# Two layers on eight cores: the first FFN's outputs joined on VectorE, and normed rows kept transposed in DRAM

**Profile.** One profiled execution on the slowest core, in us unless ns is written; L12 is line 12 of the kernel. 1 busy time (PEld: TensorE's weight loads), 2 busy tenths in 40 slices (PEclk: granted clock), 3 DMA queues, 4 the chain that ended last, 5 costly groups with the idle time before them and its releaser, 6 DMA issues.

```text
span 2102.9 us, 22209 instructions; the slowest of 8 cores (2043.3 to 2102.9 us)
## 1 busy us (share of the span) xinstructions
PE 1246.4 (59%) x5795; PEld 558.8 (27%) x5795; DVE 1327.9 (63%) x1820; ACT 647.6 (31%) x1052; POOL 480.6 (23%) x338
## 2 busy tenths in 40 slices
PE   0155445445513658877668867833527889885428
PEld 0022122122201323333233333311203334342113
DVE  5799999999742647765667667530537544445663
ACT  1223323332211213322333333221324444444540
POOL 2122222222210213323222233241340000002226
PEclk9976777677756869998878988976759999998769
DMA  9656766666785795765533232269852544547357
GB/s 183 149 135 165 185 181 176 164 185 178 138 135 155 124 149 94 144 113 129 126 94 93 73 109 74 58 193 264 218 194 71 129 125 123 136 118 264 121 160 257
DMA packets 344365, 309.26 MB, mean 147 GB/s; under 512 B 276636, under 2 KB 282156, under 8 KB 342900
## 3 DMA queue, kind: packets, MB, share of 16 engines
q1 hardware_dynamic: 317604, 209.25, 40.1%
q0 software_dynamic: 15408, 78.15, 16.1%
q10 hardware_dynamic: 11232, 20.45, 3.1%
HBM read 193.84 MB, written 104.86 MB: 142 GB/s over the span
## 4 chain that ended last, share of the span: by engine, by line
DVE 28%; PE 27%; issue 17%; DMA 9%; SPq 6%; ACT 5%; POOL 5%; ACTq 1%; another core or an unknown queue 1%; DVEq 1%; POOLq 0%
PE pp L1455 6%; DVE uam L850 5%; DVE ubuf L865 5%; PE pp L1409 5%; PE pp L1335 4%; PE pp L1337 4%; PE pp L1351 4%; SPq L452 3%; DMA zT<-xn_d 3%; PE pp L1486 3%; DVE uam L856 3%; DVE ubig L868 2%; DVE qss L903 2%; POOL s_b L1145 2%; POOL s_b L1142 2%
## 5 line engine op out<-in xcount | busy, mean ns | idle before, releaser
L1136 POOL TENSOR_TENSOR ubig<-ubig,usc 128x1024 bf16<-128x1024 bf16 (+1 forms) x136 | 250.9, 1845 | 1040.6 <-DVE ubig L868 1040.6
L1335 PE MATMUL pp<-wgT,xqT 128*128 128x512 bf16 (+1 forms) x816 | 313.0, 391 | 167.5 <-DVE ubuf L845 112.6
L1337 PE MATMUL pp<-wuT,xqT 128*128 128x512 bf16 (+1 forms) x816 | 310.9, 389 | 0.0
L1409 PE MATMUL pp<-xn1T,wim 128*128 128x512 bf16 (+1 forms) x896 | 214.1, 398 | 121.2 <-ACT slg L722 83.4
L529 ACT ACTIVATE ubig<-ubuf 128x1024 bf16<-128x1024 f32 (+1 forms) x136 | 138.4, 1018 | 424.4 <-DVE ubuf L858 345.1
L1263 PE MATMUL pp<-bias,sel 65*128 65x512 bf16 x102 | 45.9, 450 | 318.1 <-DVE qn_bf L916 234.6
L850 DVE TENSOR_REDUCE uam<-ubuf 128x64 f32<-128x1024 f32 (+1 forms) x136 | 158.6, 1166 | 83.7 <-ACT ubuf L620 30.1
L1351 PE MATMUL pp<-wdT,hqT 128*128 128x512 bf16 x748 | 182.8, 401 | 26.9 <-ACT g_t L636 17.8
L865 DVE SCALAR_TENSOR_TENSOR ubuf<-ubig,ubuf 128x1024 f32<-128x1024 bf16 (+1 forms) x136 | 159.0, 1169 | 33.5 <-ACT ubig L529 33.5
L868 DVE SCALAR_TENSOR_TENSOR ubig<-ubig,ubuf 128x1024 bf16<-128x1024 bf16 (+1 forms) x136 | 159.9, 1176 | 14.8 <-DVE ubuf L865 0.9
L858 DVE TENSOR_TENSOR ubuf<-ubuf,uam 128x1024 f32<-128x1024 f32 (+1 forms) x136 | 159.9, 1176 | 14.5 <-DVE uam L856 0.5
(11 more groups left out here) (183 smaller groups left out, 1907.6 us busy)
## 6 DMA issues: line engine op xcount, KB each, us to landing
ys_d<-ysh ACTq DMA_DIRECT2D x78, 256.0 KB, 2.9
xbuf<-xin SPq DMA_DIRECT2D x34, 512.0 KB, 4.6
weE_d<-WeE POOLq DMA_DIRECT2D x32, 512.0 KB, 6.4
wec<-weE_d POOLq DMA_DIRECT2D x8, 2048.0 KB
ubuf<-wg_nat SPq DMA_DIRECT2D x22, 512.0 KB, 3.8
ubuf<-wu_nat SPq DMA_DIRECT2D x22, 512.0 KB, 3.3
xs_d<-wq_sb SPq DMA_DIRECT2D x13, 768.0 KB, 5.1
s_scr<-s_t SPq DMA_DIRECT2D x17, 512.0 KB, 3.5
```

The source lines that it names most:

```text
L1136: e.tensor_tensor(out=out, in0=out, in1=each16(usc[r], nb), op=ALU.mult).then_inc(sm("u_full"), 1)
L1335: e.matmul(pp[2 * (s % 3)][:, 0:n], lhs, wgT[:, IFF * k + o:IFF * k + o + n], start=(k == 0), stop=(k == KC - 1))
L1337: ins = e.matmul(pp[2 * (s % 3) + 1][:, 0:n], lhs, wuT[:, IFF * k + o:IFF * k + o + n], start=(k == 0), stop=(k == KC - 1))
L1409: ins = e.matmul(pp[bank][:, 0:gn], wim[q % 4][:, 128 * c:128 * (c + 1)], xn1T[:, TP * c + go:TP * c + go + gn], start=(c == 0), stop=(c = ...
```

**Old kernel.**

| | before |
|---|---|
| time, median of 3 runs | 2101.66 us (2084.71 to 2139.57) |
| profiled execution, its own time | 2104.63 us |
| its span on the slowest core | 2102.9 us (other cores from 2043.3) |
| TensorE busy | 1246.4 us, 59% |
| VectorE busy | 1327.9 us, 63% |
| ScalarE busy | 647.6 us, 31% |
| GpSimd busy | 480.6 us, 23% |
| DMA | 309.26 MB, mean 147 GB/s |

**Task.**

```python
x = L0_attn_x
# layer 0
xn = _layernorm(x)
s = _L0_attn_ref(xn, ...)                  # linear projections, 16 heads
g = _silu(_L0_ffn_ref(xn, w_gate, w_up, w_down))
x = x + s * g
# layer 1
xn = _layernorm(x)
s = _L1_attn_ref(xn, ...)                  # convolution, gated scan, output projection
g = _silu(_L1_ffn_ref(xn, We, be, Wg, bg)) # 8 experts, top 2
x = x + s * g

def _L0_ffn_ref(x, w_gate, w_up, w_down):  # fp4_linear: both operands rounded to FP4 in blocks of 16
    gate = fp4_linear(x, w_gate)
    y = fp4_linear(x, w_up)
    h = jax.nn.silu(gate) * y
    return fp4_linear(h, w_down)

# of layer 1's FFN, the routing:
gates = jax.nn.softmax(x_flat @ Wg + bg, axis=-1)
topk_gates, topk_idx = jax.lax.top_k(gates, K)
```

**Patch.** VectorE's program now holds x1_out (the product with g and the sum with x), behind the third H unit of a tile, and GpSimd's no longer. The statistics follow it there, their last step and the norm come one and two units into the next tile. xb1 and zT have two buffers, xr has one. Each zT tile is also stored to DRAM as xn1T_d, and behind the FFN the first 13 tiles of xn1T come from it in four plain loads (group_load); only the last four are transposed from xn1_d. The router's product of a tile comes one tile later, that of the last four reads xn1T. The wdT transposes are issued three behind a unit, not five, and each third of the down product waits for its own. The casts start at unit 16 and come behind every second unit. Two small VectorE operations change their form, and some semaphores are merged.

```diff
@@ -75,6 +75,7 @@
     xn1_d = nc.dram_tensor("xn1_d", [TP, D], BF16, kind="Internal").ap()
     xs_d = nc.dram_tensor("xs_d", [128 * NBLK, D], BF16, kind="Internal").ap()
     ys_d = nc.dram_tensor("ys_d", [128 * NBLK, D], F32, kind="Internal").ap()
+    xn1T_d = nc.dram_tensor("xn1T_d", [128, KC * TP], BF16, kind="Internal").ap()
     o_d = nc.dram_tensor("o_d", [D, T_MAIN], BF16, kind="Internal").ap()
...
@@ -171,9 +172,9 @@
     hqT = [alloc("B", "hqT%d" % i, (128, IFF), BF16) for i in range(HR)]
     g_t = alloc("B", "g_t", (128, D))
     s_b = [alloc("B", "s_b%d" % i, (128, D)) for i in range(2)]
-    xr = [alloc("B", "xr%d" % i, (128, D)) for i in range(2)]
-    xb1 = alloc("B", "xb1", (128, D), BF16)
-    zT = alloc("B", "zT", (128, D), BF16)
+    xr = alloc("B", "xr", (128, D))
+    xb1 = [alloc("B", "xb1_%d" % i, (128, D), BF16) for i in range(2)]
+    zT = [alloc("B", "zT%d" % i, (128, D), BF16) for i in range(2)]
     free_group("B")
     free_group("AB")
...
@@ -386,23 +387,32 @@
 
         def s_load(t):
             e.dma_start(out=s_b[t % 2][:], in_=s_scr[128 * t:128 * (t + 1), :]).then_inc(sm("s_ld%d" % (t % 2)), 16)
-            e.dma_start(out=xr[t % 2][:], in_=pin["xin"][128 * t:128 * (t + 1), :]).then_inc(sm("xr_ld%d" % (t % 2)), 16)
+
+        def xr_load(t):
+            wt(e, "x1_full", t)
+            e.dma_start(out=xr[:], in_=pin["xin"][128 * t:128 * (t + 1), :]).then_inc(sm("xr_ld"), 16)
 
         def x1_store(t):
             e.wait_ge(sm("x1_full"), t + 1)
             e.dma_start(out=x1_scr[128 * t:128 * (t + 1), :], in_=s_b[t % 2][:]).then_inc(sm("x1_st%d" % (t % 2)), 16)
             e.wait_ge(sm("xn1_full"), t + 1)
-            e.dma_start(out=xn1_d[128 * t:128 * (t + 1), :], in_=xb1[:]).then_inc(sm("xn1_st"), 16)
+            e.dma_start(out=xn1_d[128 * t:128 * (t + 1), :], in_=xb1[t % 2][:]).then_inc(sm("xn1_st%d" % (t % 2)), 16)
 
         def s_next(t):
             e.wait_ge(sm("x1_st%d" % (t % 2)), 16 * (t // 2 + 1))
-            e.wait_ge(sm("xn1_full"), t + 1)
             s_load(t + 2)
 
-        def z_load(t):
-            e.wait_ge(sm("xn1_st"), 16 * (t + 1))
-            wt(e, "z_mm", t - 1)
-            e.dma_start_transpose(blocks(zT[:, :]), blocks(xn1_d[128 * t:128 * (t + 1), :])).then_inc(sm("zT_tx"), 16)
+        def zT_load(t):
+            e.wait_ge(sm("xn1_st%d" % (t % 2)), 16 * (t // 2 + 1))
+            wt(e, "z_mm", t - 2)
+            wt(e, "zT_st%d" % (t % 2), 16 * (t // 2))
+            e.dma_start_transpose(blocks(zT[t % 2][:, :]), blocks(xn1_d[128 * t:128 * (t + 1), :])).then_inc(
+                sm("zT_tx%d" % (t % 2)), 16)
+
+        def zT_store(t):
+            e.wait_ge(sm("zT_tx%d" % (t % 2)), 16 * (t // 2 + 1))
+            e.dma_start(out=seg(xn1T_d, TP, 128 * t, 128), in_=blocks(zT[t % 2][:, :])).then_inc(
+                sm("zT_st%d" % (t % 2)), 16)
 
         def wim_load(q):
             m, w = q // 3, q % 3
...
+            go, gn = GRL[g]
+            last = (go + gn) // 128 - 1
+            for t in (last - 1, last):
+                wt(e, "zT_st%d" % (t % 2), 16 * (t // 2 + 1) if t >= 0 else 0)
+            e.dma_start(out=seg(xn1T, TP, go, gn), in_=seg(xn1T_d, TP, go, gn)).then_inc(sm("xn1T_tx%d" % g), 16)
+
         def xn1_load(t):
-            e.wait_ge(sm("xn1_st"), 16 * (t + 1))
+            e.wait_ge(sm("xn1_st%d" % (t % 2)), 16 * (t // 2 + 1))
             e.dma_start_transpose(seg(xn1T, TP, 128 * t, 128),
                                   blocks(xn1_d[128 * t:128 * (t + 1), :])).then_inc(sm("xn1T_tx%d" % ((t + 3) // 4)), 16)
 
@@ -442,45 +459,49 @@
             e.wait_ge(sm("u_tx%d" % (i % R)), 16 * (i // R + 1))
         s_load(0)
         s_load(1)
+        xr_load(0)
         vt = [(a, b) for b in range(3) for a in range(KC)]
         for i in range(NWA, NU):
             kind, a, b = units[i]
             unit_io(i)
-            if i > NWA:
-                for va, vb in vt[0:5]:
+            if i > NWA + 1:
+                for va, vb in vt[0:3]:
                     n, o = HB[vb][1] // 128, HB[vb][0]
                     e.dma_start_transpose(blocks(wdT[:, :], D)[:, o // 128:o // 128 + n, 128 * va:128 * (va + 1)],
-                                          blocks(wdq_d[128 * va:128 * (va + 1), o:o + 128 * n])).then_inc(sm("wd_tx"), 16)
-                vt = vt[5:]
+                                          blocks(wdq_d[128 * va:128 * (va + 1), o:o + 128 * n])).then_inc(sm("wd_tx%d" % vb), 16)
+                vt = vt[3:]
             if kind == "X" and a + 2 < NT:
                 e.wait_ge(sm("x_nrm"), a + 1)
                 x_load(NT + a + 2)
-            if kind == "H" and b == 0 and a >= 4:
+            if kind == "H" and b == 0 and a >= 5:
+                zT_store(a - 5)
+            if kind == "H" and b == 1 and a >= 3:
+                xr_load(a - 2)
+            if kind == "H" and b == 1 and a >= 4:
                 x1_store(a - 4)
+            if kind == "H" and b == 2 and a >= 4:
                 s_next(a - 4)
-            if kind == "H" and b == 1 and a >= 5:
-                z_load(a - 4)
+                zT_load(a - 4)
+        for q in range(4):
+            wim_load(q)
+        group_load(0)
+        group_load(1)
         x1_store(NT - 4)
         s_next(NT - 4)
-        for q in range(4):
-            wim_load(q)
-        for t in range(5):
-            xn1_load(t)
-        z_load(NT - 4)
+        zT_store(NT - 5)
+        group_load(2)
+        xr_load(NT - 2)
         x1_store(NT - 3)
         s_next(NT - 3)
-        for t in range(5, 9):
-            xn1_load(t)
-        z_load(NT - 3)
+        xr_load(NT - 1)
+        xn1_load(NT - 4)
+        group_load(3)
         x1_store(NT - 2)
-        for t in range(9, 13):
-            xn1_load(t)
-        z_load(NT - 2)
+        xn1_load(NT - 3)
         x1_store(NT - 1)
-        z_load(NT - 1)
-        for t in range(13, NT):
-            xn1_load(t)
-        e.wait_ge(sm("mwarm_ld"), 16)
+        xn1_load(NT - 2)
+        xn1_load(NT - 1)
+        e.wait_ge(sm("bc_ld"), 32)
 
         def oT_load(c):
             o_stored(e, 4 * (c + 1))
...
@@ -649,10 +670,11 @@
                     d_out(units[i + 1][1] - 3)
                 unit_src(i + 1)
             unit_big(i)
-            if kind == "H" and a >= 3 and b == 1:
+            if kind == "H" and a >= 3 and b == 2:
                 ln_sqrt("ln1", a - 3, 128)
-            if kind == "H" and a >= 3 and b == 2:
-                xn1_norm(a - 3)
+            if kind == "H" and a >= 4 and b == 1:
+                xn1_norm(a - 4)
+        xn1_norm(NT - 4)
         for t in range(NT - 3, NT):
             d_out(t)
...
@@ -920,6 +942,15 @@
                 ins.then_inc(sm(nm + "n_full"), 1)
             for i in ua[2:]:
                 unit_step(i)
+        def x1_out(t):
+            sb = s_b[t % 2]
+            e.wait_ge(sm("g_full"), 2 * (t + 1))
+            e.wait_ge(sm("s_ld%d" % (t % 2)), 16 * (t // 2 + 1))
+            e.tensor_tensor(out=sb[:], in0=sb[:], in1=g_t[:], op=ALU.mult).then_inc(sm("x1_mul"), 1)
+            e.wait_ge(sm("x1_mul"), t + 1)
+            e.wait_ge(sm("xr_ld"), 16 * (t + 1))
...
-            if kind == "H" and a >= 3 and b == 1:
+            if kind == "H" and a >= 3 and b == 2:
+                x1_out(a - 3)
                 ln1_stats(a - 3)
-            if kind == "H" and a >= 3 and b == 2:
-                ln1_finish(a - 3)
+            if kind == "H" and a >= 4 and b == 0:
+                ln1_finish(a - 4)
         unit_round(NU - 1)
+        ln1_finish(NT - 4)
         for t in range(NT - 3, NT):
+            x1_out(t)
             ln1_stats(t)
             ln1_finish(t)
...
@@ -1134,15 +1168,6 @@
             e.wait_ge(sm("u_round"), i + 1)
             out = blocks(ubig[r][:, 0:width(i)], 16)
             e.tensor_tensor(out=out, in0=out, in1=each16(usc[r], nb), op=ALU.mult).then_inc(sm("u_full"), 1)
-
-        def x1_out(t):
-            sb = s_b[t % 2]
-            e.wait_ge(sm("g_full"), 2 * (t + 1))
-            e.wait_ge(sm("s_ld%d" % (t % 2)), 16 * (t // 2 + 1))
-            e.tensor_tensor(out=sb[:], in0=sb[:], in1=g_t[:], op=ALU.mult).then_inc(sm("x1_mul"), 1)
-            e.wait_ge(sm("x1_mul"), t + 1)
-            e.wait_ge(sm("xr_ld%d" % (t % 2)), 16 * (t // 2 + 1))
-            e.tensor_tensor(out=sb[:], in0=sb[:], in1=xr[t % 2][:], op=ALU.add).then_inc(sm("x1_full"), 1)
 
...
@@ -1159,22 +1184,18 @@
         for i in range(NU):
             kind, a, b = units[i]
             unit_scale(i)
-            if kind == "H" and b == 0 and a >= 3:
-                x1_out(a - 3)
-            if i >= NWA - 8 and done < len(CASTS):
+            if i >= 16 and i % 2 == 0 and done < len(CASTS):
                 cast(done)
                 done += 1
         def wec_load(c):
             e.dma_start(out=blocks(wec[c][:, :], D),
                         in_=weE_d[:, D * c:D * (c + 1)].rearrange("(x p) d -> p x d", p=128)).then_inc(sm("we_ld"), 16)
 
-        x1_out(NT - 3)
```

(89 more changed lines are left out.)

1 line of the change is left out of this document (removed).

**Forecast.** In the first FFN VectorE and TensorE were taken to hold each other up, neither full. Gains of about 140 us less 10 us for the casts, net 130 us, gave 1970 us, range 1925 to 2035.

**Outcome.** The edit saved 8.2% of the run time.

The kernel after took 1921.79 us, median of 4 runs (1919.95 to 1927.29), against 2097.97 us before (2084.71 to 2139.57). The ratio is 0.9184, 95% interval 0.9132 to 0.9236: 8.2% faster, some 170 us. Taken as a ratio to the 2101.66 us from which the forecast was worked out, it is 1930 us, inside the range.

What follows compares the result with a forecast made beforehand.

Steps and rivals of the forecast that it cites:

- VectorE's wait for the sum goes, and TensorE's wait for VectorE with it: First FFN: VectorE's 107 us wait for GpSimd's sum is removed, and with it what follows from it on TensorE.
- 34 to 35 us a tile: First FFN: expected tile time, from about 30.5 us of VectorE work plus some 3 us of gaps.
- It goes because the work moves to VectorE: First FFN: product and sum go on VectorE behind the third unit, inputs long ready, removing the 107 us wait.
- Two operations on VectorE cost 1.18 us each: First FFN: product and sum add about 1.18 us each, 2.4 us a tile or 40 us over 17 tiles.
- The second zT buffer gives 60 us on the five long tiles: First FFN, near 1000 us: five tiles at 47 us, also waiting for zT, give 60 us with the second buffer.
- About 115 us from the FFN in all: First FFN: nine tiles at 40.5 us give 50 us; five at 47 us, with the second zT buffer, 60 us.
- The moved casts cost 10 us: Attention stage: half of the casts move there, where DMA engines stand at six to nine tenths; 10 us charged.
- 20 us from the plain loads of xn1T: At the end: thirteen of seventeen xn1T transposes become four plain loads, a gain of 20 us.
- 5 to 10 us from the order of the wdT transposes: At the start: the order of the wdT transposes should give 5 to 10 us.

**Why the prediction was right in its sign and 48 us short.**

The main cause is the order: the statistics of x + s * g now stand one H unit later in VectorE's program. Before, VectorE came to them right behind the rounding that GpSimd waits for, and stood 7.1 us a tile while GpSimd scaled (1.93 us), multiplied (2.34) and added (2.35). With only the statistics put back to their old place, in the changed kernel with the sum on GpSimd, the time went from 1916.09 to 1994.93 us: 79 us, with VectorE again 7.09 us idle before them. In that step the granted clock from 780 to 1180 us also fell, from 0.95 to 0.88 on core 0; how much of the 79 us is TensorE's slower clock, and not the stall itself, is not separated. The other two shown causes are the casts' schedule (60 us alone in the kernel before, 39 us when undone in the one after) and a small operation's form (24 and 26 us). These parts overlap, since a stall hides other costs, and are not to be added.

What does add up is a row of kernels, each one step further: 2097.97 us before; 2034.76 with the new casts; 1994.93 with all else new but the statistics early and the sum on GpSimd; 1916.09 with the statistics late; 1921.79 with the sum on VectorE, the kernel after. The steps are 63, 40 and 79 us down and 6 up, and the intervals of the ratios leave each some 15 to 20 us either way (an estimate).

- *VectorE's wait for the sum goes, and TensorE's wait for VectorE with it.* Right, and the largest part: 7.1 us a tile became 0.2, and TensorE's 107.8 us in 14 waits became 3.7 in 12. In its place TensorE waits 4.2 us a tile for the buffer of g. The forecast of 34 to 35 us a tile was nearly met: most tiles take 35 to 36.4 us, and the gate products of all 17 take 588.0 us, 34.6 each.
- *It goes because the work moves to VectorE.* True, but not needed. With the statistics at their old place, the move took the time from 1994.93 to 1944.71 us. With the statistics late it took nothing: 1916.09 us with the sum on GpSimd, 1921.79 us on VectorE. The later place removes the wait by itself, and costs VectorE no product and sum.
- *Two operations on VectorE cost 1.18 us each.* Mis-sized: product and sum took 1.22 and 2.69 us, 3.9 and not 2.4. The sum starts while GpSimd scales, and ends 1.1 us after it, so it had waited for it. That VectorE's work still came out as forecast (30.5 us a tile; 30.6 to 30.9 measured) is luck: the small operation, 1.7 us shorter, was not in the sum.
- *The second zT buffer gives 60 us on the five long tiles.* There were four (46.8 to 47.3 us), and they are gone, but there are two ways to that. With the casts' schedule changed alone and one zT buffer, they took 40.6 to 41.1 us, like their neighbours. With the old casts in the changed kernel, they took 35.1 to 36.7 us, also like their neighbours. It took the dense casts together with something else of the old kernel (one buffer, SyncE's order, the early statistics) to make them long. What the second buffer gives by itself was not measured.
- *About 115 us from the FFN in all.* The FFN gave 113 us, but this agreement is partly luck: 39 us of it come with the casts' schedule alone, and 23 us go when it is undone, and for the casts the forecast had only a cost.
- *The moved casts cost 10 us.* Wrong in sign, and the largest error: ahead of the FFN 41 us were gained where 10 were charged, which is as much as the whole miss; 15 to 17 us of the 41 are the casts', the rest the small operation's. The cost itself is there. From 180 to 460 us the DMA share rose from 0.69 to 1.05, and VectorE, on the slowest core, was busy 252.2 us and not 260.6, with 7.9 us of waits for loads of w_up. What the forecast left out is the dense stretch that went: with a cast behind every unit at the end of the attention stage, VectorE waited 6 to 24 us on every core for a load of w_down, and with the new schedule alone at most 1.4 us. The first gate product came 15 us earlier for it.
- *Nothing was put down for the small operation.* It was read as a detail of form. Its line took 1.9 us for one column, 36 times; in the attention stage, with VectorE 93% busy, that is time: 24 to 26 us, nearly all of it ahead of the FFN.
- *20 us from the plain loads of xn1T.* From the last gate product to layer 1 the kernels with the plain loads need 43.9 to 54.5 us, those without 69.7 to 74.4; but from there to the first expert product they need 149.1 to 162.8 us and not 132.7 to 146.8. For the kernels before and after that is 29 us gained and 16 lost. Neither was tested by an edit of its own.
- *5 to 10 us from the order of the wdT transposes.* Not separated by a run. TensorE's wait for wdT did not shrink (9.1 us before, 19.4 after). Its wait from 640 to 840 us for the first xqT, transposes of the same queue, fell from 52 to 60 us on every core to 1 to 7; with the casts' schedule alone it was 40 to 49 us, with the old casts in the changed kernel 14 to 50. So casts and order both act there, and what that gives in time is open.

**What to carry to other kernels.**

Before work is moved to another engine because of a wait, put the two programs side by side: if the consumer stands right behind the instruction that releases the producer's queue, move the consumer one unit later. Here that removed the whole wait; its price was that GpSimd's product and sum now held up VectorE's own work, by 3.5 us in the tile looked at. Moving the work to the other engine was worth 50 us at the old place and nothing beside the later one. Spread background transfers evenly over the kernel and not densely over a seam between stages; a higher DMA share in a stage bound by an engine was cheaper here than a short jam. And look in the list of groups for a tiny tile with a long mean: one column at 1.9 us, where 0.21 is possible, is an operation held up and not work.

**What the runs showed of the hardware.**

VectorE and GpSimd held each other up in some operations and not in others. In the kernel after, VectorE's timeline and GpSimd's around one sum:

```profile
914.04 1.22 DVE L949 TENSOR_TENSOR s_b<-s_b,g_t 128x1024 f32<-128x1024 f32 x1
915.43 2.69 DVE L952 TENSOR_TENSOR s_b<-s_b,xr 128x1024 f32<-128x1024 f32 x1 [0.17 <-DVE s_b L949]
...
937.22 1.21 DVE L872 TENSOR_REDUCE uam<-ubuf 128x64 f32<-128x1024 f32 x1
938.54 0.89 DVE L875 TENSOR_SCALAR usc<-uam 128x64 f32<-128x64 f32 x1
```

```profile
914.27 2.77 POOL L1170 TENSOR_TENSOR ubig<-ubig,usc 128x1024 bf16<-128x1024 bf16 x1 [4.51 <-DVE ubig L890]
...
937.45 1.92 POOL L1170 TENSOR_TENSOR ubig<-ubig,usc 128x1024 bf16<-128x1024 bf16 x1 [8.81 <-DVE ubig L890]
```

GpSimd's scaling, 1.92 us otherwise, takes 2.77 us because VectorE's product runs when it starts; VectorE's sum then takes 2.69 us, ending 1.08 us behind GpSimd's end at 917.04 us. The reduction at 937.22 us, with one input, passes beside the scaling unhurt, while the 64-column TENSOR_SCALAR at 938.54 us ends at 939.43 us, just behind the scaling (939.37), 0.89 us for what is 0.20 alone. The one-column operation was held too while it had a second tensor as operand: it took 1.91 us beside a scaling of 1.93 us that began 0.04 us earlier. With a pointer scalar it was not: 0.21 us at 930.89 us of the kernel with the sum on GpSimd, beside a scaling that began at 930.86 us. Over all its 36 executions (ns, least, median and most), first in the kernel before, then with only the form changed:

```profile
L829 DVE SCALAR_TENSOR_TENSOR ln_ab<-ln_mv,ln_ab x36: 155/1907/1914, 21.5 to 1456.6; 128x1 f32<-128x1 f32 x35, 72x1 f32<-72x1 f32 x1
...
L829 DVE TENSOR_SCALAR ln_ab<-ln_mv,ln_ab x36: 209/214/215, 20.4 to 1442.2; 128x1 f32<-128x1 f32 x35, 72x1 f32<-72x1 f32 x1
```

Why the TENSOR_SCALAR of 64 columns is held and that of one column is not, no run here shows.

The Trainium skill, page "SBUF — State Buffer", section "Who interferes with whom", says that a VectorE instruction with two inputs in SBUF contends with a GpSimd instruction that reads SBUF, that the one which starts first keeps the shared port pair for its whole length, and that a reduction never contends on this chip; these lines agree with all three. The Trainium skill, page "Perfetto Trace Analysis", section "Optimizing Scalar/DVE Operations", says that offloading between the two "might not help". With the statistics late, this case agrees, with 1916.09 us for the sum on GpSimd against 1921.79 us on VectorE: what VectorE saved in work (3.9 us a tile) it lost in held operations (2.58 + 3.37 us where 1.23 + 1.22 is usual, 3.5 us). With the statistics early it does not: there the sum on VectorE was worth 50 us (1944.71 against 1994.93), for it took a wait away.
